# Attention slots of a decoder: row maxima of four heads on a diagonal, subtraction in two matmuls of 512 columns, turned scores ahead of the scores

### What does this kernel compute?

```python
h = layernorm(x)
q, k, v = (heads(h @ Wq), heads(ctx @ Wk), heads(ctx @ Wv))   # ctx is h or the context
scores = q @ k.T * scale (+ bias, or the causal mask)
probs = softmax(scores)          # the row maximum is subtracted ahead of exp
x = x + merge(probs @ v) @ Wo
```

### Which lines change?

The turned maxima, one row per head, are multiplied by the selecting matrix as they leave PSUM, so that in `max_rows` each head's row is filled only in the block of columns of that head. A matrix of ones then subtracts the maxima of four heads in one matmul of 512 columns, two per slot. TensorE's order in a slot becomes: wait for the turned buffer, bias of the turned scores, turned scores, subtraction, turn of the maxima, wait for the other buffer, mask or bias, scores. The two kinds of scores are no longer interleaved. The statistics of the normalisation lose their second buffer, which the cut leaves out.

```diff
-        max_rows = sb("max_rows", [P, 2, P], BF16)
+        max_rows = sb("max_rows", [P, 2, 4, P], BF16)
...
                         dve.wait_ge(turn_made, b + 1)
                         if b >= 2:
                             dve.wait_ge(st_made, 2 * (b - 1))
-                        nc.vector.tensor_copy(max_rows[:, b % 2, :], ring[:, (2 * s - 1) % 3, 0, 0:P]).then_inc(turn_done, 1)
+                        turned = ring[:, (2 * s - 1) % 3, 0, 0:P].rearrange("p (g t) -> p g t", g=1).to_broadcast([P, 4, P])
+                        nc.vector.tensor_tensor(max_rows[:, b % 2], turned, c.sel[:], ALU.mult).then_inc(turn_done, 1)
 
                     n = s - S_AT
                     if 0 <= n < PAIRS:
...
                                      q_parts[rows, q % 2, g * GB * P + r * P:g * GB * P + (r + 1) * P],
                                      k_parts[rows, q % 2, (g * GB + r) * nk:(g * GB + r + 1) * nk],
                                      start=fresh and g == 0, stop=g == 3, skip_group_check=True)
-                            if g == 3 and jj == 1:
-                                ins.then_inc(s_made, 1)
-                            yield
+                    ins.then_inc(s_made, 1)
 
                 def scores_turned(n, s):
 
...
                                k_parts[rows, q % 2, (g * GB + r) * nk:(g * GB + r) * nk + m],
                                q_parts[rows, q % 2, g * GB * P + r * P:g * GB * P + (r + 1) * P],
                                start=g == 0 and not of_pair(n).rel, stop=False, skip_group_check=True)
-                            yield
 
                 for s in range(last + 1):
                     n, m = s - S_AT, s - S_AT - 3
                     s_on, st_on = 0 <= n < PAIRS, 0 <= m < PAIRS
-                    if 1 <= n <= PAIRS and n % 2 == 0:
+                    def turn_maxima(n, s):
 
                         pe.wait_ge(max_done, n)
                         if n >= 4:
                             pe.wait_ge(turn_done, n // 2 - 1)
                         mm(ring[:, (2 * s - 1) % 3, 0, 0:P], row_max[:, (n // 2 - 1) % 2].rearrange("p j g -> p (j g)"),
                            c.minus_identb[:], start=True, stop=True).then_inc(turn_made, 1)
+
+                    turns = 1 <= n <= PAIRS and n % 2 == 0
                     if st_on:
                         ring_free(2 * s)
+                        if of_pair(m).rel and m % (8 * NG) == 0:
+                            pe.wait_ge(biasT_high, 6)
+                            pe.wait_ge(biasT_low, 12)
+                            pe.wait_ge(turn64_done, 4)
+                        if of_pair(m).rel:
+                            st = of_pair(m)
+                            for u in range(3):
+                                for jj in range(2):
+                                    at, to = slice(64 * jj, 64 * jj + 64), slice(32 * u, 32 * u + 32)
+                                    mm(ring[to, (2 * s) % 3, jj, :], st.w["turn64"][at, :], st.w["biasT"][at, m % 2, u, :],
+                                       start=True, stop=False, skip_group_check=True)
+                        scores_turned(m, s)
+                    if st_on:
+                        half, rows_out = m % 2, ST_ROWS(of_pair(m).nk)
+
+                        pe.wait_ge(turn_done, m // 2 + 1)
+                        for jj in range(2):
+                            rows = slice(32 * (2 * half + jj), 32 * (2 * half + jj) + 32)
+                            ins = mm(ring[0:rows_out, (2 * s) % 3, jj, :], c.onesb[rows, 0:rows_out],
+                                     max_rows[rows, m // 2 % 2].rearrange("p g t -> p (g t)"),
+                                     start=False, stop=True, skip_group_check=True)
+                        ins.then_inc(st_made, 1)
+
+                    if turns:
+                        turn_maxima(n, s)
                     if s_on:
                         ring_free(2 * s + 1)
                         st = of_pair(n)
...
                         if st.rel:
                             if n % (8 * NG) == 0:
                                 pe.wait_ge(bias_done, 1)
-                                pe.wait_ge(biasT_high, 6)
-                                pe.wait_ge(biasT_low, 12)
                                 pe.wait_ge(turn64_done, 4)
                             for u in range(4):
                                 for jj in range(2):
...
                                     at, to = slice(32 * v, 32 * v + 32), slice(32 * u, 32 * u + 32)
                                     mm(ring[to, (2 * s + 1) % 3, jj, 0:4 * st.nk], c.turnb[at, P - 32 - 32 * v:P - 32 * v],
                                        st.w["bias"][at, 2 * (n % 2) + jj, :], start=True, stop=False, skip_group_check=True)
-                    if st_on and of_pair(m).rel:
-                        st = of_pair(m)
-                        for u in range(3):
-                            for jj in range(2):
-                                at, to = slice(64 * jj, 64 * jj + 64), slice(32 * u, 32 * u + 32)
-                                mm(ring[to, (2 * s) % 3, jj, :], st.w["turn64"][at, :], st.w["biasT"][at, m % 2, u, :],
-                                   start=True, stop=False, skip_group_check=True)
-
-                    one = scores(n, s) if s_on else iter(())
-                    two = scores_turned(m, s) if st_on else iter(())
-                    for _ in range(8):
-                        next(one, None)
-                        next(two, None)
-
-                    if st_on:
-                        half, rows_out = m % 2, ST_ROWS(of_pair(m).nk)
-
-                        pe.wait_ge(turn_done, m // 2 + 1)
-                        for g in range(4):
-                            for jj in range(2):
-                                rows = slice(32 * (2 * half + jj), 32 * (2 * half + jj) + 32)
-                                ins = mm(ring[0:rows_out, (2 * s) % 3, jj, g * P:(g + 1) * P], c.sel[rows, g, 0:rows_out],
-                                         max_rows[rows, m // 2 % 2, :], start=False, stop=g == 3, skip_group_check=True)
-                        ins.then_inc(st_made, 1)
+                        scores(n, s)
 
                     for n in pairs_at(s):
                         q, r, half, nk = n // 8, n // 2 % GB, n % 2, of_pair(n).nk
...
+    c.onesb = a.sb("onesb", [P, P], BF16)
...
+                nc.vector.memset(c.onesb[:], 1.0).then_inc(cast, 1)
```

More of the change, by code:

```diff
@@ L132, in attention @@
         sb = lambda s, shape, dt: a.sb(f"{name}_{s}", shape, dt)
-        stats = sb("stats", [P, 2, GB, 6], F32)
+        stats = sb("stats", [P, GB, 6], F32)
         mean_var = sb("mean_var", [P, 2, GB, 2], F32)
@@ L158, in attention @@
         masked = sb("masked", [P, 2, P], BF16) if causal_any else None
-        r_stats = sb("r_stats", [P, 2, GB, 6], F32)
+        r_stats = sb("r_stats", [P, GB, 6], F32)
         r_mean_var = sb("r_mean_var", [P, 2, GB, 2], F32)
@@ L641, in _ @@
                                 dve.wait_ge(r_h_done, t - 1)
-                            nc.vector.bn_aggr(r_mean_var[:, t % 2, r, :], r_stats[:, t % 2, r, :]).then_inc(r_mv_done, 1)
+                            nc.vector.bn_aggr(r_mean_var[:, t % 2, r, :], r_stats[:, r, :]).then_inc(r_mv_done, 1)
                     for r in range(GB):
@@ L647, in _ @@
                                 dve.wait_ge(bo_done if of(q).biased else x_done, nth_biased(q) if of(q).biased else q + 1)
-                            nc.vector.bn_stats(r_stats[:, t % 2, r, :], c.x[:, GB * t + r, :]).then_inc(r_stats_done, 1)
+                            nc.vector.bn_stats(r_stats[:, r, :], c.x[:, GB * t + r, :]).then_inc(r_stats_done, 1)
                     if (q := group_at(s, 5)) is not None:
@@ L665, in _ @@
                                     dve.wait_ge(h_done_act, nth_causal(q - 2))
-                            nc.vector.bn_aggr(mean_var[:, q % 2, r, :], stats[:, q % 2, r, :]).then_inc(mv_done, 1)
+                            nc.vector.bn_aggr(mean_var[:, q % 2, r, :], stats[:, r, :]).then_inc(mv_done, 1)
                     for r in range(GB):
@@ L670, in _ @@
                                 x_ready(dve, q)
-                            nc.vector.bn_stats(stats[:, q % 2, r, :], c.x[:, GB * (q % NG) + r, :]).then_inc(stats_done, 1)
+                            nc.vector.bn_stats(stats[:, r, :], c.x[:, GB * (q % NG) + r, :]).then_inc(stats_done, 1)
                     if rel and 50 <= s < 68:
```

### What does the profiler show before the change?

One profiled execution on the slowest core, in us unless ns is written; L12 is line 12 of the kernel. 1 busy time (PEld: TensorE's weight loads), 2 busy tenths in 40 slices (PEclk: granted clock), 3 DMA queues, 4 the chain that ended last, 5 costly groups with the idle time before them and its releaser, 6 DMA issues. The chain is left out here.

```text
span 2187.7 us, 71030 instructions
## 1 busy us (share of the span) xinstructions
PE 1691.0 (77%) x29612; PEld 1111.4 (51%) x29614; DVE 1312.9 (60%) x2693; ACT 1163.5 (53%) x1630; POOL 1238.6 (57%) x1113
## 2 busy tenths in 40 slices
PE   4888888998958937877777628889988999998244
PEld 2555555666636824554444404545555566665133
DVE  2677765666527776866665425787774455554463
ACT  2677777777723425644444305656665666665032
POOL 4355444666534608888888745767775354452134
PEclk9899998999968968989888858999997999999557
DMA  5444443545411113333333344333433344443122
GB/s 167 137 139 144 146 140 113 152 146 153 144 55 29 39 49 88 69 70 68 70 69 57 37 99 140 118 102 118 128 112 114 102 139 139 140 138 103 40 73 38
DMA packets 225507, 225.66 MB, mean 103 GB/s; under 512 B 62336, under 2 KB 171696, under 8 KB 225200
## 3 DMA queue, kind: packets, MB, share of 16 engines
q1 hardware_dynamic: 199856, 201.62, 30.5%
q0 software_dynamic: 25344, 19.62, 6.5%
HBM read 143.12 MB, written 78.42 MB: 101 GB/s over the span
## 5 line engine op out<-in xcount | busy, mean ns | idle before, releaser
L474 ACT ACTIVATE A_probs<-A_ps_ring 128x1024 f32<-128x1024 f32 (+1 forms) x512 | 524.5, 1025 | 316.9 <-PE A_ps_ring L809 313.1
L597 DVE TENSOR_REDUCE A_row_max<-A_ps_ring 128x8 bf16<-128x1024 f32 (+1 forms) x512 | 516.0, 1008 | 275.1 <-PE A_ps_ring L725 271.5
L827 PE MATMUL A_ps_o<-A_probs,A_v_ones 128*32 128x128 f32 x8192 | 339.5, 285 | 13.7 <-POOL A_probs L461 11.6
L1477 POOL DMA_INDIRECT M_experts_rows<-table,M_experts_index x144 | 179.4, 1246 | 144.2 <-DMA M_experts_index<-list 101.5
L1491 POOL DMA_INDIRECT acc<-M_experts_res,M_experts_index x128 | 210.0, 1640 | 43.7 <-issue 42.4
L827 PEld LDWEIGHTS A_ps_o<-A_probs,A_v_ones 128*32 128x32 f32 x8192 | 197.4, 111 | 71.0 <-POOL A_probs L461 13.7
L725 PE MATMUL A_ps_ring<-A_k_parts,A_q_parts 32*128 32x128 f16 (+1 forms) x4096 | 189.3, 211 | 30.6 <-ACT A_probs L474 24.4
L740 PE MATMUL A_ps_ring<-A_q_parts,A_k_parts 32*128 32x128 f16 x4096 | 209.8, 221 | 0.0
L809 PE MATMUL A_ps_ring<-A_max_rows,sel 32*128 32x128 bf16 x4096 | 204.4, 218 | 0.0
L725 PEld LDWEIGHTS A_ps_ring<-A_k_parts,A_q_parts 32*128 32x128 f16 x4096 | 111.4, 95 | 156.7 <-issue 132.1
L1561 ACT ACTIVATE M_experts_act_g<-M_experts_ps_g 128x512 f32<-128x512 f32 x128 | 75.8, 594 | 189.8 <-PE M_experts_ps_u L1739 189.8
(11 more groups left out here) (232 smaller groups left out, 3840.3 us busy)
## 6 DMA issues: line engine op xcount, KB each, us to landing
A_q_parts<-parts_q SPq DMA_DIRECT2D x128, 256.0 KB, 3.3
parts_q<-A_q_both SPq DMA_DIRECT2D x64, 256.0 KB, 2.5
A_k_parts<-parts_k SPq DMA_DIRECT2D x64, 256.0 KB, 3.1
numerators<-A_raw SPq DMA_DIRECT2D x64, 256.0 KB
A_outT<-numerators SPq DMA_DIRECT2D x64, 256.0 KB, 3.3
A_outT<-reciprocals SPq DMA_DIRECT2D x64, 256.0 KB, 3.2
A_k_parts<-parts_k SPq DMA_DIRECT2D x64, 154.0 KB, 2.8
parts_k<-A_k_both SPq DMA_DIRECT2D x32, 256.0 KB, 3.0
```

The lines of the kernel that those rows point to most:

```text
L474: nc.scalar.activation(probs[0:nk, n % 4, :], ring[0:nk, (2 * s) % 3].rearrange("p j n -> p (j n)"), ACT.Exp, scale=scale).then_inc(exp_do ...
L597: nc.vector.tensor_reduce(row_max[:, b % 2, 2 * half:2 * half + 2, 0:4], ring[:, (2 * s + 1) % 3, :, 0:4 * nk].rearrange("p j (g k) -> p j ...
L827: ins = mm(ps_o[32 * g:32 * g + VW, j * P:(j + 1) * P], v_ones[:, q % 3, r, 4 * j + g, :], probs[:, n % 4, (4 * jj + g) * P:(4 * jj + g + ...
L1477: nc.gpsimd.indirect_dma_start(out=rows[:, q, t, :], out_offset=None, in_=table, in_offset=bass.IndirectOffsetOnAxis(ap=index[:, e, at:at ...
```

### What were the times without the change?

| | before |
|---|---|
| time, median (lowest to highest) | 2189.71 us (2185.25 to 2201.18) |
| profiled execution, its own time | 2189.39 us |
| span of its trace | 2187.7 us |
| PE, PEld, DVE, ACT, POOL busy, share of the span | 77%, 51%, 60%, 53%, 57% |
| A0, 200 to 300 us: Exps, so us per slot | 46, so 2.17 |
| A1, 400 to 500 us | 47, so 2.13 |
| A2, 1450 to 1550 us | 38, so 2.63 |
| A3, 1750 to 1850 us | 39, so 2.56 |
| PE busy in 60 to 310 us (A0) | 213.51 of 250 us |
| PE busy in 1600 to 1850 us (A2's end, A3) | 230.47 of 250 us |
| DVE busy in 60 to 310 us | 180.38 of 250 us |

### What happened to the run time?

Change in run time: +1.8%.

The changed kernel takes 2224.72 us, the median of four runs (2221.12 to 2253.21), against 2187.48 us before in the same set. The ratio is 1.0184, with a 95% interval of 1.0104 to 1.0265: it is slower, by some 37 us; the lowest of the four, 2221.12 us, lies above all runs of before. The prediction was 2147 us.

A forecast was written before the change was run, and what follows sets the result against it. The prediction took a ring of waits, not one engine, to bound the attention slots. Stage gains of 13, 26 and 10 us less a loss of 6 gave net 43 us off 2190: 2147 us, 2090 to 2205 in 8 of 10 cases.

The forecast's parts named there:

- A ring of waits: In the 512 attention slots: 0.25 us wait, 0.24 + 0.39 us matmuls and 1.02 us Exp, about 1.9 us a turn.
- Run apart: Sixteen score matmuls on four row groups, split into eights on two groups each: about 0.2 us more TensorE per slot.
- The terms of the sum: Gains per stage of 128 slots: first 13 us, second 26, causal 10; last a loss of 6; net 43 us.
- a loss of 0.05 us per slot: Last stage, 128 slots, bias matmuls keeping TensorE at 92%: 6 us lost in all.
- a gain of 0.08 us: Causal stage, per slot, with masks and rotations on a fuller TensorE: 10 us gained over 128 slots.
- a net gain of 4: Second layer: the causal stage's gain of 10 us and the last stage's loss of 6 us.
- a gain of 39 us: First layer: first stage 0.1 us a slot, 13 us; second stage, shorter maxima, 0.2 us a slot, 26 us.
- The freed Exp: Turned scores and subtraction run during the Exp before; without projections, up to 0.6 us of matmuls per slot leaves the ring.
- VectorE's product: The 0.29 us copy of maxima becomes a product of about 0.69 us: +0.2 us of VectorE per slot.
- The other side: TensorE bounds most slots; lost overlap costs 0.2 us in about 300 slots: 2245 us; slower by over 1%: chance 0.14.

### Why was the prediction wrong?

The main cause: the new order puts the turn of the maxima, masks, biases and a wait for the Exp between turned scores and scores. These two kinds use different row groups of TensorE's array, and ran together before in every slot that has both; afterwards they did so in 124 of 253 slots of the first layer and in none of the second. TensorE was the bound of the second layer's slots (busy for 185 of 190 us before, for all of them after), so those went from 2.57 and 2.59 us to 2.75 and 2.79. With TensorE's order alone put back the kernel took 2192.8 us, ratio 0.9999 to before (0.9979 to 1.0020). With the new order kept and only the small copy and the eight narrow subtractions put back it was as slow or slower, ratio 1.0259 (1.0217 to 1.0302). With the new order of turned scores, subtraction and scores kept, but the turn put behind the scores and masks, biases and their wait ahead of both kinds, the second layer's slots were back at 2.57 to 2.62 us.

- **A ring of waits bounds the kernel, not one engine.** Wrong for the second layer, and the step that failed. The idle time ahead of the Exp was read as its price, but it was a consequence: after the change that idle time fell from 30.1 to 22.7 us in a stretch of 100 us of the last stage, and three Exps fewer were done. TensorE was busy for 185 of 190 us before and for all of them after. The ring was also misread in one place: 0.33 us was taken for all that the Exp leaves idle, but in the slot that was read the Exp ended at 302.19 us and the next one started at 303.00. Another operation (L485) ran between:

```profile
301.13 1.06 ACT L474 ACTIVATE A_probs<-A_ps_ring 128x1024 f32<-128x1024 f32 x1
302.10 0.58 ACT L485 ACTIVATE A_raw<-A_ps_o 128x512 f32<-128x512 f32 x1
```

From start to start these two Exps are 1.87 us apart, near the 1.9 us that the prediction added up, and below the 2.17 us of a slot of the first stage.

- **Run apart, the scores need 0.2 us more of TensorE per slot.** The mechanism was right, and for the last stage the size: +0.20 us a slot, +0.18 in the causal stage. In 1800 to 1990 us the two kinds of scores hold 0.48 us of TensorE's starts per slot, against 0.24 before; the turn and the values, which had waits behind them before, hold 0.09 us less. In the causal stage the stretch that holds turn, mask, both kinds of scores and subtraction grew by 0.33 us (1.02 us from 1562.70 us on before, 1.35 us from 1560.91 us on after). The prediction did not see that in odd slots of the first layer, which have no turn, nothing is lost, and that it is what stands between that decides: with the sixteen matmuls in two blocks of eight, all else as before, the ratio was 1.0010 (0.9985 to 1.0035).
- **The terms of the sum.** The last stage was put at a loss of 0.05 us per slot, though its TensorE was at 92% busy, and the loss was 0.20. The causal stage was put at a gain of 0.08 us and lost 0.18. At the steady rates that is 49 us over 256 slots, where a net gain of 4 was entered. In the one trace of the new order without a long fall of the clock (the one with copy and narrow subtractions put back) the second layer lost 34 us; the 15 us between the two lie outside the steady stretches and were not taken apart. The first layer was put at a gain of 39 us; in the traces before and after it gained 2 (569 to 567).
- **The freed Exp is worth something.** Right in kind as far as the runs go, too large in size. With the turn behind the scores and masks, biases and their wait ahead of them, the kernel took 2180.3 us, ratio 0.9945 (0.9919 to 0.9971), and the first layer 552 us against 569: 18 us, not 39. Three single traces with the old order have 560, 569 and 574 us there, so 8 to 22 us is what they allow. The second layer gained nothing (690 us against 685). In that kernel the scores still start apart in 70 of 253 slots of the first layer, where TensorE reaches them ahead of the Exp's end. What bounds the first layer's slots was not tried.
- **VectorE's product adds 0.2 us per slot.** It does (0.68 us against 0.27 on average, every other slot), and costs no time: with TensorE's old order and this product kept the ratio was 0.9999.
- **The other side.** The prediction named this outcome, TensorE as the bound and the overlap lost, at 2245 us, with a chance of 0.14 for slower by over 1%. It measured 2224.7. The bound was to be seen in the table of before: PE busy 230 of 250 us in the second layer.

The Trainium skill's page "TensorE: Matmul & The Clock Gate", section "The mechanism", says that matmuls on different row groups of the array overlap; the traces agree (the sixteen score matmuls of four row groups start within 0.19 us before the change). Its section "Step-by-step: what each phase is for" says that matmuls stay in program order and only weight loads are pulled ahead. Here the traces differ: in the changed kernel scores are recorded as started at 146.32 us, ahead of the subtraction at 146.48 us that precedes them in the program, and the measurement decides.

### What carries over to other kernels?

When small matmuls share the array by row groups, put nothing that uses all rows, and no wait that may still be open, between the groups: here their order among themselves was free, and what stood between was not. Before a wait is taken off the path, look at the busy time of the engine that would have to do the work sooner, stage by stage; where it was at 92% and more here, its work per slot was the sum, and the idle time of its neighbours was no reserve. Check a reordering for the overlap that it breaks, by the spread of starts and not by the busy time of the group, which barely moved here (15.6 and 14.3 us for 39 and 36 slots).

### What did the runs show of the hardware?

- TensorE started matmuls of a free row group ahead of earlier ones in the program: two blocks of eight started alternately, within 0.22 us, and scores started at 146.32 us ahead of a subtraction at 146.48. A turn over all 128 rows ended that (1.03 us from the turned scores to the values in place of 0.54, of which 0.16 is the turn itself), and so did masks or biases over all four row groups (none of 253 slots overlapped) and, in the kernel with the turn behind the scores, a wait for an Exp that had not ended (71 slots of the first layer). The same wait cost nothing in the 182 slots where the two kinds overlapped.
- The turn of 128 columns takes 0.16 us from its start to the next one's. Eight turned scores, four after four in each of two row groups, take 0.23 us ahead of the subtraction, so an estimate for 128 columns is 0.06 us. Eight scores take 0.33 us ahead of the values and 0.32 ahead of the turn. In each of these longer ones a matmul over all 128 rows comes next or is the one timed; whether that is what costs the 0.1 us was not tried by itself.
- Eight subtractions of 128 columns and two of 512 take the same 0.31 us, though six weight loads went.
- In the changed kernel's trace the granted clock went from 1.00, with TensorE busy 58 of 60 us, to a mean of 0.63 in 1440 to 1520 us, which cost some 24 us of that execution (an estimate from its slots against those of the trace with copy and narrow subtractions put back). Whether the denser stream brings this about was not tried.
